# Four graph phases and the index phase of a GNN kernel: products formed in PSUM, rows copied to PSUM by ScalarE, index work reordered

**Profile.** One profiled execution on the slowest core, in us unless ns is written; L12 is line 12 of the kernel. 1 busy time (PEld: TensorE's weight loads), 2 busy tenths in 40 slices (PEclk: granted clock), 3 DMA queues, 4 the chain that ended last, 5 costly groups with the idle time before them and its releaser, 6 DMA issues. The chain is left out here.

```text
span 4568.9 us, 52265 instructions
## 1 busy us (share of the span) xinstructions
PE 3111.3 (68%) x13816; PEld 2060.6 (45%) x13816; DVE 3300.0 (72%) x7795; ACT 2067.6 (45%) x5449; POOL 2812.7 (62%) x2813
## 2 busy tenths in 40 slices
PE   7247777588882665647888688765867888476662
PEld 2035556366662444424444344434644444244441
DVE  9778887799965777667775567679976767765552
ACT  8147776588874777735656011102431111033331
POOL 0057775777747777577775777730017777257776
PEclk9679999799995666668777777767887878688886
DMA  5057776799986888769998566737986666287772
GB/s 151 25 161 252 248 258 218 232 325 325 329 264 199 294 305 294 265 230 345 353 349 304 181 204 198 205 115 275 373 301 184 201 203 204 72 323 243 247 241 75
DMA packets 609629, 1093.63 MB, mean 239 GB/s; under 512 B 144143, under 2 KB 348759, under 8 KB 608750
## 3 DMA queue, kind: packets, MB, share of 16 engines
q1 hardware_dynamic: 518422, 906.28, 58.9%
q0 software_dynamic: 90912, 184.01, 13.4%
HBM read 544.99 MB, written 583.13 MB: 247 GB/s over the span
## 5 line engine op out<-in xcount | busy, mean ns | idle before, releaser
L1846 PE MATMUL psB<-w,hsT 128*128 128x256 f32 x1568 | 569.7, 490 | 0.0
L2074 POOL DMA_INDIRECT out<-C,node_i x392 | 405.9, 1035 | 226.8 <-issue 114.7
L1821 ACT ACTIVATE hsT<-psA 128x512 f32<-128x512 f32 x224 | 114.9, 542 | 930.6 <-PE psA L1832 919.2
L1781 DVE TENSOR_TENSOR KV<-psB,E 128x512 f32<-128x512 f32 x448 | 277.0, 619 | 328.2 <-PE psB L1846 327.8
L918 POOL DMA_INDIRECT R<-t,src_i x392 | 395.8, 1010 | 152.9 <-issue 152.9
L682 POOL DMA_INDIRECT R<-in_x,xidx_i x392 | 395.8, 1010 | 147.8 <-issue 147.8
L918 POOL DMA_INDIRECT R<-t,gl_i x392 | 399.0, 1018 | 126.6 <-issue 126.3
L1408 POOL DMA_INDIRECT R<-t,gl_i x392 | 395.1, 1008 | 126.7 <-issue 126.4
L1715 POOL DMA_INDIRECT H<-hx,gl_i x392 | 386.5, 986 | 119.5 <-issue 119.5
L1715 POOL DMA_INDIRECT H<-c,gl_i x392 | 384.6, 981 | 119.5 <-issue 119.5
L1846 PEld LDWEIGHTS psB<-w,hsT 128*128 128x128 f32 x1568 | 322.4, 231 | 148.7 <-issue 82.9
(11 more groups left out here) (414 smaller groups left out, 7853.9 us busy)
## 6 DMA issues: line engine op xcount, KB each, us to landing
sums<-R SPq DMA_DIRECT2D x224, 448.0 KB, 4.9
t<-O SPq DMA_DIRECT2D x112, 448.0 KB, 4.2
edge_emb<-E SPq DMA_DIRECT2D x112, 448.0 KB, 4.9
E<-edge_emb SPq DMA_DIRECT2D x112, 448.0 KB, 5.1
vj<-KV SPq DMA_DIRECT2D x112, 448.0 KB
V<-vj SPq DMA_DIRECT2D x112, 448.0 KB, 7.0
t<-O SPq DMA_DIRECT2D x56, 462.0 KB, 2.8
xe<-R SPq DMA_DIRECT2D x56, 448.0 KB
```

What stands on the lines that cost most here:

```text
L1781: nc.vector.tensor_tensor(KV[:, v % VB, lo:lo + n, :, :], psB[:, b, 0:n * 2 * P].rearrange("p (j c d) -> p j c d", c=2, d=P), E[:, v % QB, ...
L1846: ins = nc.tensor.matmul(bank[:, j * 2 * P:(j + 1) * 2 * P], hsT[:, v % 2, (lo + j) * P:(lo + j + 1) * P], st.w4[:, conv, 0:2 * P], start= ...
L2074: nc.gpsimd.indirect_dma_start(out[:, :], bass.IndirectOffsetOnAxis(st.node_i[:, t:t + 1], 0), C[:, u % OB, j * P:(j + 1) * P], None, boun ...
```

**Starting point.**

| what | value |
|---|---|
| time, median of 3 executions | 4550.19 us (4544.83 to 4550.2) |
| profiled execution, its own time | 4570.83 us |
| profiled execution, span | 4568.9 us |
| PE / DVE / ACT / POOL busy | 3111.3 / 3300.0 / 2067.6 / 2812.7 us |
| DMA, mean | 239 GB/s |
| 1200 to 1700 us (SAGE 2 for the most part): DVE / ACT / POOL busy of 500 us | 359.60 / 353.42 / 340.45 us |
| 2560 to 2900 us (score): PE / DVE / POOL busy of 340 us | 281.32 / 231.77 / 259.79 us |

**Computes.**

```python
h = relu(layernorm(x))
def sage_gcn(h, W, b):                      # three layers, LN + relu after the first two
    agg = segment_sum(h[src], dst, N)
    return ((agg + h) * inv[:, None]) @ W + b
x = x + sage3(h)
h = relu(layernorm(x))
def transformer_conv(x, src, dst, edge_attr, ...):     # twice, 4 heads
    q, k, v = x @ Wq + bq, x @ Wk + bk, x @ Wv + bv
    e = edge_attr @ We
    k_j, v_j = k[src] + e, v[src] + e
    alpha = (q[dst] * k_j).sum(-1) / sqrt(C)           # the scores, by head
    attn = segment_softmax(alpha, dst)
    return segment_sum(attn * v_j, dst) + x @ Wskip + bskip
return x + conv2(conv1(h))
```

**Modification.** Three things. In the score phase the keys are added to the edge part in place in PSUM, the values go to a buffer `V` of their own, and the product with the queries reads the keys from PSUM. In SAGE 2, residual and scatter ACT copies the second operand of one DVE instruction (`L`, or `V`) into banks 2 and 3 of `psA`; the transposes then have one set of two banks. In the index phase the shift indices are made right behind the list, the work on weights and biases follows in two parts, ACT spreads the biases, and the copy of the slot numbers moves into the next phase.

```diff
 # index_phase, vector: the block of weights and biases moved from here ...
             nc.vector.tensor_copy(padded...).then_inc(s["listed"], 1)
-            (weights: aux, wt, bt, w - mean, b0 - mean; biases in three bf16 parts; 26 copies of spread())
             dve.wait_ge(s["prefix"], 1)
             ... (start, other_i, a_f, o_f, shift_i -> s["shift"]; hot_a)
+            (weights and the first two parts of the biases)
             dve.wait_ge(s["joined"], 1)
             ... (ranked -> s["ranks"])
+            (third part, biases3, ones3, eps; then_inc(s["biases"], 1))
             dve.wait_ge(st.got.sem, got)
             ...
-            dve.wait_ge(s["aux"], 32)
-            link(nc.vector.tensor_copy(st.aux[:, :, 1], st.slot_n[:, :]))     # now first in first_phase
 # index_phase, sync
-            sp.wait_ge(s["aux"], 32)
 # index_phase, scalar
+            act.wait_ge(s["biases"], 1)
+            (spread(): 26 activations Copy)

 # sage_phase (layer 2), vector; resid_phase has the same with A for X
-                nc.vector.tensor_tensor(x, x, wide(L[:, u % LB, :]), ALU.add).then_inc(s["xe"], 1)
+                dve.wait_ge(s["own"], u + 1)
+                for h, (lo, n) in enumerate(HALVES):
+                    part = X[:, u % NB, lo * P:(lo + n) * P]
+                    ins = nc.vector.tensor_tensor(part, part, psA[:, 2 + h, 0:n * P], ALU.add)
+                    if h == 0:
+                        own.link(ins)
+                ins.then_inc(s["xe"], 1)
 # scalar
+            def own_rows(u):
+                act.wait_ge(ld[u % LB], 16 * (u // LB + 1))
+                if u >= 1:
+                    act.wait_ge(s["xe"], u)
+                for h, (lo, n) in enumerate(HALVES):
+                    ins = act.activation(psA[:, 2 + h, 0:n * P], L[:, u % LB, lo * P:(lo + n) * P], ACT.Copy)
+                ins.then_inc(s["own"], 1)
                 if k < NU:
                     squares(k)
+                if not embed and k + 1 < NU:
+                    own_rows(k + 1)
 # tensor, transposes(u)
-                    if u >= slots:
-                        pe.wait_ge(s["ht"], 2 * (u - slots) + h + 1)
+                    if u >= 1:
+                        pe.wait_ge(s["ht"], 2 * (u - 1) + h + 1)

 # score_phase, vector, for each of four pairs of columns
-                nc.vector.tensor_tensor(KV[:, v % VB, lo:lo + n, :, :], psB[:, b, ...], E[...], ALU.add
-                                        ).then_inc(s["kv"], 1)
+                pair = psB[:, b, 0:n * 2 * P].rearrange("p (j c d) -> p j c d", c=2, d=P)
+                e = E[:, v % QB, lo:lo + n, :]
+                own.mark(nc.vector.tensor_tensor(pair[:, :, 0, :], pair[:, :, 0, :], e, ALU.add))
+                own.mark(nc.vector.tensor_tensor(V[:, v % VB, lo:lo + n, :], pair[:, :, 1, :], e, ALU.add))
+                dve.wait_ge(s["fill"], v + 1)
+                own.wait()
+                nc.vector.tensor_tensor(prod[:, v % 2, lo:lo + n, :], pair[:, :, 0, :], Q[:, v % QB, lo:lo + n, :],
+                                        ALU.mult).then_inc(s["kv"], 1)
 # scores(v)
-                nc.vector.tensor_tensor(prod[:, v % 2, :, :], KV[:, v % VB, :, 0, :], Q[:, v % QB, :, :], ALU.mult
-                                        ).then_inc(s["kq"], 1)
-                dve.wait_ge(s["kq"], v + 1)

 # scatter_phase: ACT stages V in psA banks 2 and 3, SP refills V after that, DVE reads it from PSUM
-                nc.vector.tensor_tensor(split(R[:, u % GB, :, :]), split(V[:, u % LB, :, :]), att..., ALU.mult)
+                for h, (lo, n) in enumerate(HALVES):
+                    ins = nc.vector.tensor_tensor(split(R[:, u % GB, lo:lo + n, :]), split(psA[:, 2 + h, ...]),
+                                                  att[:, lo:lo + n, :]..., ALU.mult)
```

More of the change, by code:

```diff
@@ L118, in index_phase @@
                                   "prefix", "listed", "padded", "placed", "joined", "ranks", "slots", "shift", "fence",
-                                  "aux", "hot_a"])
+                                  "aux", "hot_a", "biases"])
     with ExitStack() as ctx:
@@ L292, in _ @@
                 sp.dma_start(st.slot_n[:, :].rearrange("p (g j) -> p g j", j=J),
-                             st.slot_of.rearrange("(g p j) -> p g j", p=P, j=J)).then_inc(s["aux"], 16)
-            sp.wait_ge(s["aux"], 32)
+                             st.slot_of.rearrange("(g p j) -> p g j", p=P, j=J)).then_inc(st.slots_in, 16)
             sp.wait_ge(st.filled, 16 * (MPARTS + 1))
@@ L513, in _ @@
                                   ).then_inc(s["listed"], 1)
+            dve.wait_ge(s["prefix"], 1)
+            link(nc.vector.tensor_copy(start[:, :], st.psB[:, 2, 0:3]))
+            link(nc.vector.tensor_copy(other_i[:, :], start[:, 1:3]))
+            link(nc.vector.tensor_scalar(a_f[:, :], start[:, 1:3], 0.5, 1.0 / EC, ALU.add, ALU.mult))
+            link(nc.vector.tensor_scalar(a_f[:, :], a_f[:, :], -0.5, MAGIC, ALU.add, ALU.add))
+            link(nc.vector.tensor_scalar(a_f[:, :], a_f[:, :], MAGIC, None, ALU.subtract))
+            link(nc.vector.scalar_tensor_tensor(o_f[:, :], a_f[:, :], -float(EC), start[:, 1:3], ALU.mult, ALU.add))
+            link(nc.vector.tensor_scalar(o_f[:, :], o_f[:, :], -1.0, float(EC), ALU.mult, ALU.add))
+            link(nc.vector.tensor_scalar(o_f[:, 1:2], o_f[:, 1:2], float(3 * EC), None, ALU.add))
+            link(nc.vector.scalar_tensor_tensor(o_f[:, :], part_f[:, :].broadcast_to([P, 2]), float(6 * EC), o_f[:, :],
+                                                ALU.mult, ALU.add))
+            nc.vector.tensor_copy(shift_i[:, :], o_f[:, :]).then_inc(s["shift"], 1)
+            for h in range(2):
+                link(nc.vector.tensor_scalar(hot_a[:, h, 0, :], col128[:, :], a_f[:, h:h + 1], None, ALU.is_equal))
+                link(nc.vector.tensor_scalar(a_f[:, h:h + 1], a_f[:, h:h + 1], 1.0, None, ALU.add))
+                link(nc.vector.tensor_scalar(hot_a[:, h, 1, :], col128[:, :], a_f[:, h:h + 1], None, ALU.is_equal))
+            nc.vector.tensor_scalar(incl[:, :], incl[:, :], start[:, 0:1], -1.0, ALU.add, ALU.add
+                                    ).then_inc(s["hot_a"], 1)
+            dve.wait_ge(s["hot_a"], 1)
             dve.wait_ge(s["load"], 16 * n_plain)
@@ L535, in _ @@
             link(nc.vector.tensor_tensor(left[k3, :], left[k3, :], part(1), ALU.subtract))
+            dve.wait_ge(s["joined"], 1)
+            for h in range(2):
+                ins = nc.vector.tensor_copy(ranked[:, h, :], st.psA[:, 2 + h, 0:EC])
+                if h == 0:
+                    link(ins)
+            ins.then_inc(s["ranks"], 1)
             link(nc.vector.tensor_copy(part(2), left[k3, :]))
@@ L542, in _ @@
             link(nc.vector.memset(st.eps[:, :], EPS))
[L544 to L581, removed]
+            nc.vector.memset(wmean[:, :], 0.0).then_inc(s["biases"], 1)
             dve.wait_ge(st.got.sem, got)
@@ L605, in _, with spread @@
                 act.activation(hot_p[:, t % RB, :], row[:, :], ACT.Sign, bias=pd[:, t:t + 1]).then_inc(s["hot_p"], 1)
+            act.wait_ge(s["biases"], 1)
+            def spread(slot, lo, width):
+                for r in range(0, BANK, width):
+                    act.activation(st.bias[0:3, slot, r:r + width], biases3[0:3, lo:lo + width], ACT.Copy)
+            for layer in range(3):
+                spread(st.B_SAGE + layer, (8 + layer) * P, P)
+            for c in range(2):
+                spread(st.B_KV + c, 4 * c * P, 2 * P)
+            spread(st.B_QS, 2 * P, 2 * P)
+            spread(st.B_Q2, (4 + 2) * P, P)
+            spread(st.B_SKIP2, (4 + 3) * P, P)
         @block.tensor
@@ L767, in node_aux @@
                                       ).then_inc(s["aux"], 1)
+            dve.wait_ge(st.slots_in, 16)
+            own.link(nc.vector.tensor_copy(st.aux[:, :, 1], st.slot_n[:, :]))
             for k in range(items + 2):
@@ L872, in sage_phase @@
     LB, OB, NB, AHEAD, EB, XB, VB = 4, 4, 4, 3, 4, 4, 4
-    names = (["fence", "step", "xe", "sq", "ve", "sd", "rs", "nm", "tp", "ht", "y", "o", "tail", "rel", "ang", "tenc", "etp",
+    names = (["fence", "step", "own", "xe", "sq", "ve", "sd", "rs", "nm", "tp", "ht", "y", "o", "tail", "rel", "ang", "tenc", "etp",
               "ea", "ey", "eo", "o2", "tx"]
@@ L927, in load @@
                 if u >= LB:
-                    sp.wait_ge(s["xe"], u - LB + 1)
+                    sp.wait_ge(s["xe" if embed else "own"], u - LB + 1)
                 sp.dma_start(L[:, u % LB, :], edge_unit(self_e, u)).then_inc(ld[u % LB], 16)
@@ L998, in sums @@
                                                      st.ew[:, u * J:(u + 1) * J], ALU.subtract))
-                dve.wait_ge(ld[u % LB], 16 * (u // LB + 1))
+                if embed:
+                    dve.wait_ge(ld[u % LB], 16 * (u // LB + 1))
                 if u >= NB:
@@ L1136, in features @@
                         act.wait_ge(s["y"], 2 * (u - 2) + h + 1)
```

(67 more changed lines are left out.)

7 lines of the change are left out of this document (2 added, 5 removed).

**After the run.** Change in run time: -1.3%.

| | before | after |
|---|---|---|
| time, median of 4 executions each | 4550.19 us (4544.83 to 4552.07) | 4489.03 us (4481.31 to 4496.66) |
| ratio after / before | | 0.9865, 95% interval 0.9849 to 0.9880 |
| profiled execution, its own time | 4570.83 us | 4496.66 us |
| span of the profiled execution | 4568.9 us | 4494.8 us |

The kernel became 61.2 us faster (1.35%); 80 us were forecast, and the time lies inside the range of 4430 to 4520 us. In both kernels the profiled execution took longer than the median, by 20.6 us before and by 7.6 us after, so the two traces differ by 74.1 us of span and not by 61.

What follows compares the result with a forecast made beforehand. POOL's stream of indirect DMAs was taken to bound the changed phases. Score 12 us twice, scatter 18, SAGE 2 and residual 8 each make 58 us; with index 25, 83 us, about 4468; predicted 4470 us, range 4430 to 4520.

Steps and rivals of the forecast that it cites:

- POOL's stream of indirect DMAs sets the pace of the changed phases: Changed phases: POOL seldom waits for DVE; a DMA takes 0.94 to 0.98 us, 1.86 us just after an all-SBUF DVE instruction starts.
- Scatter, forecast 18 us: Scatter: its only all-SBUF instruction goes, so POOL's whole excess, 1035 - 980 ns times 392, 21.6 us, goes; counted as 18 us.
- Index, forecast 25 us: Index phase: first indirect DMA about 5 us after the list gives 18 us; end wait and copy, 6.9 us, leave the path.
- SAGE 2 and residual, forecast 8 us each: SAGE 2, residual: a second equal all-SBUF instruction stays, so about half comes back, 14 and 12 us; counted as 8 each.
- ACT's load and the DMA engines, named as brakes: ACT gets about 0.96 us more per unit, 54 us in SAGE 2; residual moves close to what the DMA engines can.
- Score, forecast 12 us each: Each score phase: the excess of POOL's mean, about 986 - 945 ns times 392, 16 us, goes; counted as 12 us.
- the forecast rise of about 1 us per unit: Score: DVE's work per unit rises from about 7 to 8 us, still under POOL's 8.7 us.
- The danger named for this phase: Score: DVE holds PSUM, PE idles, its clock falls, about 9.9 us per unit; with ACT-bound SAGE 2, 4600 us; slower overall 0.06.
- The sum, 83 us: Whole kernel: 58 us from score, scatter, SAGE 2 and residual plus 25 us from index, so about 4468 us.

Runs made afterwards that it cites:

- three more kernels with the change in the score phase: Changed kernel with operands in SBUF (4519.26 us), with values stored in 512-byte pieces (4487.08 us), with SAGE 2 and residual's remaining all-SBUF product removed (4448.81 us).
- the last kernel tried: Changed kernel with SAGE 2 and residual's first all-SBUF product removed, seven 128-column instructions reading the own row from PSUM; 4448.81 us, ratio 0.9777.

**Why the prediction was right in direction and mechanism, and too large.**

**The main cause of the measured 61.2 us** is two things. POOL's indirect DMAs are no longer stretched by DVE instructions that read two large SBUF operands: with the same instructions, waits and copies, but the staged operands in SBUF instead of PSUM, the kernel took 4519.26 us, 30.2 us more than the changed kernel's 4489.03. And the shorter index phase: that part alone took the kernel from 4550.48 to 4523.86 us, 26.6 us. Together 56.8 us. The 4.4 us that are left are less than these differences are sure to (the 61.2 us themselves have an interval of 55 to 69), and they are a sum of larger terms of both signs: one long score product per unit became four short ones, which left the two score streams 10.0 and 7.8 us shorter than before even with their keys in SBUF; the score phases end later after their last gather, which works against it.

**That POOL's stream of indirect DMAs sets the pace of the changed phases: right.** Here a stream is the time from the start of the first to the end of the last of a phase's 392 DMAs. The gaps between them add up to about 119 us in every phase of every kernel, so a stream's length moved only with the time of one DMA. With the one large product that still read two SBUF operands in SAGE 2 and residual also replaced, by instructions that read one from PSUM, the mean of one DMA fell to 951 ns, both streams to 492 us and the kernel to 4448.81 us. The page of the Trainium skill titled "SBUF — State Buffer", section "Who interferes with whom", states that a DVE instruction with two SBUF inputs contends with a GpSimd instruction that reads SBUF, and that one with at most one SBUF input, outside the 2-port performance modes, does not. The runs agree. In scatter 43 DMAs started under the weighting with its values in SBUF before the change, and took 18.9 us more than 0.98 us each; 50 took 13.8 us more with the weighting in halves and still in SBUF; 49 took 0.1 us more with it in PSUM.

**Scatter, forecast 18 us: right.** The stream went from 525.1 to 506.6 us, 18.5 us. It took 522.2 us in the trace of the kernel with the index part alone, whose code is here the old one, so the gain is known to some 3 us.

**Index, forecast 25 us: right, a little low.** 22.9 us came from the earlier start of the first gather: 17.9 us up to the first indirect DMA, where 18 were forecast, and 5.0 behind it for 6.9. Some 4.8 us more, not forecast, came from the stretch between the first phase and SAGE 1 (33.7 to 28.9 us), which the kernel with the index part alone also shows (29.0 us); why moving index work shortens it is open.

**SAGE 2 and residual, forecast 8 us each: the term that was mis-sized, most of all in SAGE 2.** The step said that of two equal all-SBUF instructions in a row about half of the stretching would go with one, 14 and 12 us, less something for ACT's load and for the DMA engines. The traces gave 3.6 us in SAGE 2 (518.1 to 514.5) and 6.2 us in residual (514.3 to 508.1); against the trace of the kernel with the index part alone, whose code in these phases is the old one, SAGE 2 gained nothing (513.9 us) and residual 3.1 us (511.2). The two instructions are not equal, because a DMA that the first one stretches ends while the second runs, and the next, 0.30 us later, starts as the second ends. The timeline of before in SAGE 2, DVE and POOL:

```profile
1516.40 1.09 DVE L1039 TENSOR_TENSOR X<-R,lastf 128x896 f32<-128x896 f32 x1
1517.18 1.12 POOL L918 DMA_INDIRECT R<-t,gl_i  x1 [0.30 <-issue]
1517.52 1.09 DVE L1041 TENSOR_TENSOR X<-X,L 128x896 f32<-128x896 f32 x1
1518.62 0.95 POOL L918 DMA_INDIRECT R<-t,gl_i  x1 [0.30 <-issue]
```

Counted over the whole stream (what each DMA takes over 0.945 us, put down to the DVE instruction that was running at its start), the first product of SAGE 2 before had 49 starts and 17.1 us of the 28.5 us of excess, the second 11 starts and 9.0 us. After, the product that stayed has 55 starts in 56 units and 23.1 us of 24.9: that of the second went, that of the first grew. In residual the first went from 14.2 us (and 7.9 us for the second) to 15.9 us. ACT's load and the DMA engines, named as brakes, were none: with ACT's copies unchanged and the first product gone too, the streams took 491.8 and 492.1 us.

**Score, forecast 12 us each: the gain was right, a cost at the end was left out.** The streams fell by 13.5 and 11.8 us, for the most part because the product of keys and queries was cut in four: with the keys kept in SBUF the first stream was already 10.0 us shorter than before, and what its DMAs lost under the product was down from 14.7 to 4.6 us. But the time from the last gather to the next phase's first DMA rose. It was 115.2 and 107.6 us before, 113.2 and 101.9 with the index part alone, 118.5 and 110.9 in the changed kernel; three more kernels with the change in the score phase have 116.8 to 118.8 and 107.8 to 110.4. So the rise is clear in the first score phase, 2 to 6 us, and in the second between nothing and 9 us, 3 us by the two traces of before and after. When the last gathers have landed, DVE works without a pause on what has piled up. The timeline of before, end of the first score phase, DVE's reductions of three units:

```profile
3028.84 1.09 DVE L1793 TENSOR_REDUCE dots<-prod 128x28 f32<-128x896 f32 x1
...
3034.99 1.09 DVE L1793 TENSOR_REDUCE dots<-prod 128x28 f32<-128x896 f32 x1
...
3041.13 1.08 DVE L1793 TENSOR_REDUCE dots<-prod 128x28 f32<-128x896 f32 x1
```

The same in the changed kernel:

```profile
2976.22 1.08 DVE L1831 TENSOR_REDUCE dots<-prod 128x28 f32<-128x896 f32 x1
...
2983.49 1.08 DVE L1831 TENSOR_REDUCE dots<-prod 128x28 f32<-128x896 f32 x1
...
2990.75 1.08 DVE L1831 TENSOR_REDUCE dots<-prod 128x28 f32<-128x896 f32 x1
```

A unit takes DVE 7.27 us there for 6.15 us before. This is the forecast rise of about 1 us per unit; it is hidden while a unit of gathers takes POOL 8.8 us (492.3 / 56) and shows at the end. The danger named for this phase, PE starved until score is bound by it, did not come: the granted clock over 340 us of the first score phase was 0.81, 0.78 before, and all but one of POOL's 784 gaps in the two score phases were "issue".

**The sum, 83 us.** The index part gave 26.6 us by the medians, for 25; the rest gave 34.6 us for 58. Which terms of the rest were too high depends a little on the trace that one starts from. The terms were read from a profiled execution of 4570.83 us, 20.6 us over its kernel's median. The trace of the kernel with the index part alone lies only 2.1 us over its median, and against it the rest adds up to 32.2 us: scatter 15.6, score 14.8 and 13.6, residual 3.1, SAGE 2 -0.6, the two ends of score -5.3 and -9.0. So SAGE 2 and residual together were some 13 us too high (6 us against the trace of before), and the ends of score took up to 14 us (7 us against the trace of before) that the sum did not have. The stretching itself varies: the first phase, whose code is the same but for a copy at its head, took 515.1, 513.3, 526.9, 512.3, 520.9 and 513.9 us in six profiled executions. The time came out inside the range although two terms were missed: the range was wide enough for both.

**What to carry to other kernels.**

Where GpSimd issues indirect DMAs without a pause, look in the timeline for those that take longer than the rest, and for the DVE instruction under which they start; if it has two SBUF inputs, move one to PSUM, or fold two instructions into one that reads PSUM. Do it for every such instruction of the loop: moving an operand of the second of two neighbours gave 0 to 4 us in SAGE 2, replacing the first as well 23 us more. Where an operand can't be moved, a product cut in four short ones catches less: that took about 10 of 14.7 us in a score phase. Before sizing such a term, compare the profiled execution's own time with the median, and take the excess from more than one execution.

**What the runs showed of the hardware that was not expected.**

- Only the start of an indirect DMA is sensitive. In SAGE 2 of the changed kernel the one at 1503.97 us (0.94 us long) was running when DVE's all-SBUF product began at 1504.72 and was not stretched; the next one started under it at 1505.22 and took 1.42 us. It ended 0.83 us after the product (1506.64 against 1505.81). In the traces of before and after, 239 and 121 DMAs started under no such instruction while a long one (1.1 us) began behind them, and none of them took more than 1.01 us.
- DVE was hardly slowed in return. A product that began well behind the start of a DMA took its 1.09 us. Only where the two started within about 0.04 us of each other did it take longer, up to 1.17 us, and then the DMA kept its 0.94 us; when the DMA started 0.05 us or more behind the product, the product took 1.09 us and the DMA up to 1.88. The changed kernel in SAGE 2, DVE and POOL:

```profile
1375.48 1.16 DVE L1043 TENSOR_TENSOR X<-R,lastf 128x896 f32<-128x896 f32 x1
1375.52 0.94 POOL L921 DMA_INDIRECT R<-t,gl_i  x1 [0.30 <-issue]
```

- The same page of the Trainium skill, "SBUF — State Buffer", states in its section "SBUF: two separate sides" that whichever of the two starts first gets the shared ports for its whole instruction and the other fully blocks. For a DMA that starts under a DVE product the traces agree: a stretched one ends 0.81 to 0.86 us after the product, whether it started 0.05 or 0.7 us behind its start. For DVE behind an indirect DMA of 0.94 us the longest delay in these traces is 0.08 us, and the measurement decides.
- `scalar_tensor_tensor` on 896 columns with two SBUF operands does the same as `tensor_tensor`: in the first phase of before, one began at 264.87 us, and a gather that started at 264.97 took 1.81 us for 0.94.
- The seven 128-column instructions that read PSUM in the last kernel tried took 1.90 us together, less than the product and the sum that they replace (1.09 + 1.27 us).
